# More products on ones in the retention loop and in the fourth attention of an eight-layer kernel

## The edit

The entries `r1_half` and `r1_each` of the table go from 0 to 1: one product between the two halves of the scores of tiles 0 and 1, and one ahead of `attend` in tiles 1, 2 and 3. `b1_turned` goes from 9 to 26, ahead of the first turned weights of the fourth attention, and a new entry `b1_half` puts two products in each of the three places between its turned weights and values.

```diff
-        "b0_turned": 4, "f3": 1, "r1": 7, "r1_half": 0, "r1_first": 1, "r1_each": 0, "f5": 5, "b1": 5,
-        "b1_scores": 12, "b1_turned": 9, "b1_y": 21, "f7": 6}
+        "b0_turned": 4, "f3": 1, "r1": 7, "r1_half": 1, "r1_first": 1, "r1_each": 1, "f5": 5, "b1": 5,
+        "b1_scores": 12, "b1_turned": 26, "b1_half": 2, "b1_y": 21, "f7": 6}
...
             keep_warm(WARM["b1_turned"], O0)
             diff_turned(0)
+            keep_warm(WARM["b1_half"], XB)
             diff_attend(0)
+            keep_warm(WARM["b1_half"], XB)
             diff_turned(1)
+            keep_warm(WARM["b1_half"], YB)
             diff_attend(1)
             keep_warm(WARM["b1_y"], O0)
```

## What the kernel has to compute

```python
# retention, per chunk of 128 tokens
scores = jnp.einsum('bhtd,bhsd,hts->bhts', qi, ki, mask)
intra = jnp.einsum('bhts,bhsd->bhtd', scores, vi)
cross = jnp.einsum('bhtd,ht,bhde->bhte', qi, lam_t, S)
o = scale * (intra + cross)
...
# fourth attention
att = jnp.einsum('bnqd,bnkd->bnqk', q, k)
att = jax.nn.softmax(att.astype(jnp.float32), axis=-1)
diff = att[:, :, :H, :H] - lam * att[:, :, H:, H:]
out = jnp.einsum('bnah,bhnd->bnad', diff, v)
out = out * jax.lax.rsqrt(jnp.mean(out * out, axis=-1, keepdims=True) + EPS)
out = out * (1.0 - LAM_INIT)
out = out.reshape(b, n, DIM)
return out @ Wo.T + bo
```

## Where the time went without the edit

| what | value |
|---|---|
| time, median of 3 runs | 213.6 us (213.21 to 214.33) |
| the profiled execution, its time | 214.19 us |
| its span, slowest core (7) | 212.1 us |
| spans of the 8 cores | 202.3 to 212.1 us |
| mean granted clock, core 7 / core 6 | 0.911 / 0.975 |
| TensorE matmul busy, core 7 | 185.7 us (88%) |
| VectorE busy | 119.3 us (56%) |
| keep-warm products, line 952, on SE / on O | 31.8 / 19.0 us |

### One profiled run, no edit

How to read it: one execution, slowest core, us unless ns; L and a number is a source line. 1 busy time by engine, 2 the same in 40 slices (tenths; PEclk the granted TensorE clock), 3 DMA queues, 4 the chain that set the end, 5 groups by cost and what they waited for, 6 DMA issues and landing times.

```text
span 212.1 us, 3378 instructions; the slowest of 8 cores (202.3 to 212.1 us)
## 1 busy us (share of the span) xinstructions
PE 185.7 (88%) x1336; PEld 153.5 (72%) x1336; DVE 119.3 (56%) x271; ACT 81.9 (39%) x180; POOL 50.1 (24%) x46
## 2 busy tenths in 40 slices
PE   7699799968948989977997899979994999999994
PEld 6487667646726767866666799858884778879993
DVE  2225746677976986757856353552299364054433
ACT  1123958831074640874124243501248404004331
POOL 5102898000452002499422100040000000020000
PEclk9799859999988999999769999999997556999999
DMA  5979799910000000000000000004650001200001
GB/s 124 275 133 308 195 292 296 270 40 0 0 0 0 3 0 0 0 3 0 3 0 2 0 3 0 0 3 118 131 53 0 3 0 23 76 0 3 0 0 49
DMA packets 20494, 12.76 MB, mean 60 GB/s; under 512 B 11840, under 2 KB 18880, under 8 KB 20480
## 3 DMA queue, kind: packets, MB, share of 16 engines
q1 hardware_dynamic: 16544, 10.91, 20.2%
q10 hardware_dynamic: 3936, 1.65, 3.1%
HBM read 11.25 MB, written 1.31 MB: 59 GB/s over the span
## 4 chain that ended last, share of the span: by engine, by line
PE 62%; DVE 17%; ACT 7%; DMA 6%; issue 4%; POOL 1%; POOLq 0%; ACTq 0%; DVEq 0%
PE SE L1018 11%; PE SE L1051 6%; PE O L952 5%; PE O L1110 4%; PE XY L1090 4%; PE O L1027 4%; DMA ident<-in_ident 3%; PE O L976 3%; PE SE L952 3%; PE SE L987 2%; PE SE L1077 2%; PE SE L976 2%; ACT mask L413 2%; PE XY L963 2%; PE SE L1243 2%
## 5 line engine op out<-in xcount | busy, mean ns | idle before, releaser
L952 PE MATMUL SE<-ones 128*128 128x256 f32 x122 | 31.8, 402 | 1.1 <-POOL ones L343 1.1
L952 PEld LDWEIGHTS SE<-ones 128*128 128x128 f32 x122 | 23.5, 202 | 4.0 <-POOL ones L343 1.1
L319 POOL TENSOR_TENSOR rstd<-spread_of,half_pow 128x1 f32<-128x1 f32 x12 | 7.1, 592 | 78.5 <-DVE spread_of L598 78.5
L952 PE MATMUL O<-ones 128*128 128x256 f32 x74 | 19.0, 416 | 0.0
L952 PEld LDWEIGHTS O<-ones 128*128 128x128 f32 x74 | 15.3, 210 | 3.0 <-issue 0.6
L1027 PE MATMUL O<-w_high,hid_parts 128*128 128x256 f32 x64 | 14.0, 286 | 0.8 <-DVE hid_parts L703 0.8
L1018 PE MATMUL SE<-xT_high,w_high 128*128 128x256 f32 x64 | 13.1, 286 | 0.3
L701 DVE TENSOR_TENSOR heads_out<-SE,heads_out 128x256 f32<-128x256 f32 x16 | 6.8, 425 | 11.6 <-ACT heads_out L445 11.3
L717 DVE TENSOR_REDUCE row_neg<-SE 128x4 f32<-128x1024 f32 x8 | 9.7, 1222 | 6.1 <-PE SE L1077 6.1
L466 ACT ACTIVATE big<-SE,row_neg 128x256 f32<-128x256 f32 x32 | 12.5, 489 | 1.3 <-DVE row_neg L717 1.3
L1018 PE MATMUL SE<-xT_high,w_low 128*128 128x256 f32 x64 | 12.8, 282 | 0.0
(11 more groups left out here) (235 smaller groups left out, 413.3 us busy)
## 6 DMA issues: line engine op xcount, KB each, us to landing
w_low_raw<-in_w SPq DMA_DIRECT2D x2, 1024.0 KB, 12.1
w_a<-in_w SPq DMA_DIRECT2D x1, 1024.0 KB, 13.7
w_a_q<-in_a_q SPq DMA_DIRECT2D x1, 512.0 KB, 6.7
w_a_k<-in_a_k ACTq DMA_DIRECT2D x1, 512.0 KB, 9.0
ternary_q_raw<-in_r_q SPq DMA_DIRECT2D x1, 512.0 KB, 8.4
ternary_k_raw<-in_r_k SPq DMA_DIRECT2D x1, 512.0 KB, 9.1
ternary_o_raw<-in_r_o SPq DMA_DIRECT2D x1, 512.0 KB, 9.6
w_a_v<-in_a_v SPq DMA_DIRECT2D x1, 256.0 KB, 7.5
```

What stands on the lines that cost most here:

```text
L319: pool.tensor_tensor(rstd[:, t:t + 1], spread_of[:, t:t + 1], half_pow[:, t:t + 1], ALU.pow).then_inc(sem[f"{p}_rstd"], 1)
L952: pe.matmul(to[:, 0:2 * P], ones[:], ones[:].rearrange("p (a n) -> p a n", a=1).to_broadcast([P, 2, P]), start=True, stop=True)
```

## Timing with the edit

New time over old: 1.0148, so slower.

The change made the kernel slower: 216.67 us median against 213.97 us for the kernel before on the same chip, a ratio of 1.0148 with a 95% interval of 1.0087 to 1.0209. The profiled execution took 216.71 us; its slowest core is now core 5, with a span of 214.6 us.

What follows compares the result with a forecast made beforehand. The prediction took core 7, the slowest, as the bound, with TensorE's half rate set against the delay of added products. It summed 213.6 + 0.1 (attention) - 0.5 (retention loop) = 213.2 us, range 210.8 to 216.0.

Steps and rivals of the forecast that it cites:

- The 26 products ahead of the turned weights: Fourth attention: at 0.444 us each they take 11.55 us and end at 166.45, 4.35 us after the weights were ready.
- The two halves that turn the weights and apply them to the values: Fourth attention: 6.97 us as on core 6 plus 2.67 us for three pairs, about 1.0 us filling waits: 8.6 us.
- core 6 was said to have kept the full rate: Fourth attention before the change: core 6 took 2.00 us for its turning products and 9.33 us for the last keep-warm.
- the +0.1 us put into the sum for the attention: Fourth attention on core 7: output product starts at 185.6 against 185.5 us; the higher clock merely buys back the delay.
- which the maximum over cores partly hides: Fourth attention: cores that throttled less lose a microsecond or two, partly hidden because the slowest core sets the time.
- The heads: After the fourth attention's attended values: the heads follow 10.58 us later, as on core 6, before the output product.
- that of the retention loop: Retention loop: holding the clock returns 1.8 us; five products cost 2.2 us, about 1.3 on the path; net 0.5 gained.
- The named way to the other side: Feed-forward after the loop: a core at full rate through the loop drops to half; time near 215.5 us; slower overall 0.33.

## Review

### Why the prediction was wrong

The prediction was 213.2 us, within 210.8 to 216.0; the kernel took 216.67 us.

**The main cause of the loss** is the 17 products added ahead of the first turned weights of the fourth attention (TensorE turns the softmax weights before it applies them to the values). They hold TensorE 4.1 us beyond the moment at which VectorE has the weights ready (from the scores to the first turned weights 9.89 us before, 14.02 us after), and the higher clock gives only 2.85 us of it back on the median core. With these 17 taken back and all else of the change in place, the kernel took 212.15 us, 0.9986 of the kernel before; the attention's entries alone made it 1.0104, the loop's products alone 1.0043.

**What held.** The 26 products ahead of the turned weights were to take 11.55 us and took 11.49. The two halves that turn the weights and apply them to the values, pairs of products included, were to take 8.6 us and took 8.54 on all cores. The clock stayed at 1.00 in the loop and in both halves on all cores. One reading was loose: core 6 was said to have kept the full rate, but before its turned weights its nine products took 5.84 us (4.15 on core 7), at a clock of 0.50 from 152 to 154 us.

**The step that failed** is the +0.1 us put into the sum for the attention. It is the balance of core 7, the most throttled; cores which throttled less were to lose a microsecond or two, "which the maximum over cores partly hides". The maximum hid little: the attention's entries alone cost 1.04%, about 2.2 us (1.2 to 3.3 by the interval), and in the trace of that run the attention of the median core had grown by 1.3 us (31.48 to 32.81). The sum took the late core for a fully throttled one. In the profile of before it was: core 7 came last to the retention loop (98.58 us, the earliest core 94.67) and was one of four at a clock of 0.50 through both halves; three of these, core 7 among them, took 33.12 to 33.14 us over the attention, the most of all. It need not be: in the trace with the loop's products alone, whose attention has the old entries, the two cores that came last to the loop (99.58 and 98.65 us) took 30.35 and 30.57 us over the attention, and no core more than 30.62. Against that, the 32.8 to 33.5 us that the median core takes with the new entries are a loss of 2.2 to 3.2 us. How often the late core was throttled fully in the other runs of before, no trace shows.

On top of this the slowest core of the run after lost time in places that the prediction took as fixed. The heads, the attention's output on its way through memory, were to come 10.58 us after the last attended values and came after 10.60 to 12.11 us. Before it was 9.96 to 11.18, and with the same attention and the old loop 9.96 to 10.80, so whether the change lengthens this step stays open. As the last 42 half-products at full rate end sooner (9.33 us instead of 11.38), TensorE stood idle for 2.85 us on that core. The clock then fell to 0.56 over the next 3 us, and from the output product to the last layer's first product it took 7.28 us instead of 5.95 on the cores beside it, which had been idle for 1.33 to 2.27 us and stayed at 1.00. From the slowest core before to the slowest after, the span grew by 2.5 us: 1.5 in the attention (33.13 to 34.67) and 1.4 behind it, less the 0.4 us by which the second core began the attention sooner.

**The mis-sized term** is that of the retention loop: holding its clock was to give 1.8 us for five products that cost 1.3, a gain of 0.5 us. The gain was right in size: the old loop takes 14.83 us at a mean clock of 0.77 against 13.02 at full rate, though the prediction does not say how VectorE's 9.52 busy us give this figure. The cost was not: the products put 1.93 us on the path, since the scores, the masks and the next scores form one chain through TensorE's order, and a product in front of scores delays the masks (eight masks that ran without a gap in 3.82 us took 4.72). The loop went from 14.84 to 14.96 us, and its products alone made the kernel about 0.9 us slower (0.1 to 1.7 by the interval); the loop and the step behind it account for 0.2 us of this.

**The named way to the other side** was a fall of the clock in the feed-forward that follows the loop, on a core at full rate through the loop. It exists, but it is not what made the kernel slower. Before, the one such core took 19.59 us over that feed-forward at a clock of 0.91, the others 18.11 to 18.15. In the profile after, all cores took 18.10 to 18.16. With the attention's entries alone, with the loop's products alone and with 16 products instead of 26, one core in each trace took 19.59 to 19.61, and it was never the slowest.

On the clock itself, the sixteen turning products take 3.68 us at a granted clock of 0.50 and 1.89 us at 1.00, about twice. The loop ran at a mean clock of 0.77 on seven cores before, and at 1.00 on all cores with five more products in it. The Trainium skill, in "TensorE: Matmul & The Clock Gate", section "What's actually happening", says that the gate has two states, 1.2 and 2.4 GHz, and that activity releases it. The traces agree with the two states, and with the second as far as this loop shows it (core 6 held 1.00 there before, without the five).

### What to carry to other kernels

In this kernel products that only keep TensorE's clock up cost nothing until the operand behind them was ready (9.88 to 9.90 us to the turned weights with 16 on five cores, 9.89 with 9), and nearly their full length after that (14.02 us with 26): count them up to that moment (16 here, 7.2 us against 7.1 us of waiting), not beyond. That holds for the clock at which they are counted: on three of eight cores the 16 ran at a lower clock and took 8.65 us or more. Before adding any, compare what the clock returns on the median core with what the products cost on every core: a sum made on the most throttled core flattered this change. In a chain that goes back and forth between TensorE and another engine, look at whether that engine runs without gaps; where it did here, in the masks of the retention loop, a product between two links was not free (five products of 2.2 us added 1.93).

### What the runs showed that was not expected

Products meant to hold the clock can come too late and then stretch: with 16 of them ahead of the turned weights, three cores had already dropped during the score products, behind a pause of 0.8 to 1.6 us and with matmuls of 32x32 tiles, and the same 32 half-products took 8.65 to 9.92 us instead of 7.17. A fourth core paused for 0.83 us at the same place and did not drop, so what decides it stays open.

A faster stage may bring on the next fall of the clock: at full rate the last products end some 2 us sooner, while the heads still take their way through memory, and on one core of eight the idle 2.85 us were followed by a granted clock of 0.56. Windows of core 5 after, the wait and what follows it (busy us of TensorE, weight loads, VectorE, ScalarE, GpSimd with counts; then the clock):

```profile
184.00:187.00 3.00, 0.53 (x2) 0.49 (x3) 0.00 (x0) 0.00 (x0) 0.00 (x0) 1.00 0.03 7
187.00:190.00 3.00, 3.00 (x9) 2.43 (x8) 1.66 (x6) 0.00 (x0) 0.55 (x1) 0.56 0.00 0
```
